# Two 8-head attention layers of a graph network put into one block of engine programs

### What is the reference?

```python
def _L2_gnn_ref(x, adj, W, a1, a2):          # layer 3: the same without the elu
    Wh = jnp.einsum('nd,hdo->hno', x, W)
    f1 = jnp.einsum('hno,ho->hn', Wh, a1)
    f2 = jnp.einsum('hno,ho->hn', Wh, a2)
    e = jax.nn.leaky_relu(f1[:, :, None] + f2[:, None, :], negative_slope=0.2)
    e = jnp.where(adj[None, :, :] > 0, e, NEG_INF)
    attention = jax.nn.softmax(e, axis=-1)
    h_prime = jnp.einsum('hnm,hmo->hno', attention, Wh)
    return jnp.transpose(jax.nn.elu(h_prime), (1, 0, 2)).reshape(x.shape[0], HEADS * OUT_DIM)
...
x = _layernorm(x + _L2_gnn_ref(x, adj, L2_gnn_W, L2_gnn_a1, L2_gnn_a2), axis=-1)
x = _layernorm(x + _L3_gnn_ref(x, adj, L3_gnn_W, L3_gnn_a), axis=-1)
```

### What does the change do?

Both layers share one set of buffers (`EightBuffers`) and one block. Each engine's program of a layer is cut into prologue, projection and attention, and they are strung together; layer 3 has no prologue of its own, its parts are called from within layer 2's attention. The last six row tiles of layer 2 are finished from within layer 3's projection (`tail`). The f1 rows go to memory in three batches, signs of unit 0 are made in both layers from projection tile 12 on (before: from tile 19), eight pairs of tiles are made ahead instead of four, the first head's values are cut in four pieces, and R is made within unit 0. Layer 3's first masks are loaded within layer 2's unit 30. Buffers of the projection lie over those of attention in another way than before, and finishing in layer 2 takes a new row tile every 8 pairs instead of 10.

```diff
-        for n, layer in enumerate(eight):
-            with ExitStack() as s:
-                heads_layer(nc, s, m, f"L{n + 2}", n, layer, layer["elu"], out)
-            m.end_stage()
+        with ExitStack() as s:
+            e = EightBuffers(nc, s, m)
+            two = eight_heads(nc, m, e, "L2", 0, eight[0], eight[0]["elu"], out, None)
+            three = eight_heads(nc, m, e, "L3", 1, eight[1], eight[1]["elu"], out, two)
+            both_heads_layers(nc, two, three)
+        m.end_stage()
...
-EARLY = GROUPS[2][0]
+BATCHES = ((0, 7), (7, 7), (14, 12))
+S_RING, W_RING = 4, 8
-    AHEAD = S_RING
+AHEAD = W_RING
-    PIECES = ((0, 4), (4, 10), (14, 12))
+    PIECES = ((0, 4), (4, 6), (10, 8), (18, 8))
-    SPREAD, LENGTH, LAG = (10, 10, 8) if elu else (8, 10, 8)
+    SPREAD, LENGTH, LAG = 8, 10, 8
+    ROWS_BACK = 12
+    signs_behind = lambda t: 0 if t < ROWS_BACK else 2 if t in (ROWS_BACK + 4, ROWS_BACK + 8) else 1
+    MOMENTS = ((0, HELD), (HELD, T)) if before else ((0, T),)
# SyncE, attention
+                if following and n == len(UNITS) - 3:
+                    for c in range(C):
+                        following.load_W(c)
+                if following and n == len(UNITS) - 2:
+                    for t in range(GROUPS[0][1]):
+                        following.load_first_mask(t)
+                if following and n == len(UNITS) - 1:
+                    following.load_y(0)
+                    following.load_y(1)
# SyncE, projection
+                k = t // 2 - 4
+                if tail and t % 2 == 0 and 0 <= k < T - HELD:
+                    tail.store(HELD + k)
+                    if HELD + k + 2 < T:
+                        tail.load_x(HELD + k + 2)
# ScalarE, projection
+                if tail and t % 2 and t // 2 < T - HELD:
+                    tail.bend(HELD + t // 2)
+                if tail and t == 15:
+                    find_deviations(1)
+                if tail and t == 16:
+                    load_exp()
+                for q in range(2):
+                    t0, cnt = BATCHES[q]
+                    if t == t0 + cnt + 3:
+                        act.wait_ge(rows_out, q + 1)
+                        act.dma_start(m.batches[q].rearrange("h (t p) -> (h t) p", p=P), turned[0:H * cnt, q])\
+                           .then_inc(rows_stored[q], 16)
+                    if t == t0 + cnt + 4:
+                        if before and q == 0:
+                            act.wait_ge(before.sign_made, len(UNITS) * T)
+                        act.wait_ge(rows_stored[q], 16)
+                        act.dma_start(f1_row[:, q, 0:cnt * P], m.batches[q][0].partition_broadcast(P))\
+                           .then_inc(f_here[q], 16)
+                if t == ROWS_BACK:
+                    act.wait_ge(f_here[0], 16)
+                for j in range(signs_until(t), signs_until(t + 1)):
+                    ...
+                    make_sign(0, j)
# ScalarE, attention
+                    if following and n == len(UNITS) - 2 and jp == 6:
+                        following.find_deviations(0)
+                        following.load_exp()
+                    if following and n == len(UNITS) - 2 and jp > 8:
+                        following.round_W(jp - 9)
+            if following:
+                for t in range(2):
+                    following.normalise_first(t)
+                for t in range(2):
+                    following.copy_xT(t)
# VectorE, projection
+                if tail and t % 2 == 0 and t // 2 < T - HELD:
+                    for s in range(3):
+                        tail.finish_step(HELD + t // 2, s)
+                if tail and t % 2 and 3 <= t < 3 + 2 * (T - HELD):
+                    for s in (8, 9):
+                        tail.finish_step(HELD + t // 2 - 1, s)
+                if tail and t == 14:
+                    find_variances(1)
+                if tail and t == 16:
+                    finish_moments(1)
+                for pair in range(signs_until(t - 1) // 2, signs_until(t) // 2):
                     select_below(0, pair)
                     select_above(0, pair)
...
+            turn_out(2)
+            for k in range(3):
+                for s in range(STEPS):
+                    cut_first(k, s)
# VectorE, attention
+                        if jp == AHEAD:
+                            for s in range(STEPS):
+                                cut_first(3, s)
+                        if jp == AHEAD + 1:
+                            make_R()
...
+                    if following and n == len(UNITS) - 2:
+                        if jp == 1:
+                            following.add_columns()
+                            following.find_variances(0)
+                        if jp == 10:
+                            following.finish_moments(0)
+                    if following and n == len(UNITS) - 1 and jp < C:
+                        following.cut_W(jp)
+            if following:
+                for t in range(2):
+                    following.cut_xT(t)
             close(len(UNITS) - 1)
# TensorE
+            elif before:
+                pe.wait_ge(before.evacuated, tiles_before[-2] + 2 * (t + 1))
...
+                    if following and n == len(UNITS) - 1 and blk == len(BLOCKS) - 1:
+                        following.turn_x(0)
+                        following.turn_x(1)
...
+        def _(dve):
+            a, b = two.vector(dve), three.vector(dve)
+            a.prologue()
+            a.projection(None)
+            a.attention(b)
+            b.projection(a)
+            b.attention(None)
```

More of the change, by code:

```diff
@@ L1156, in heads_layer @@
[L1156 to L1177, removed]
@@ L1187, in heads_layer @@
[L1187 to L1191, removed]
+    batch_of = lambda t: [q for q, (t0, cnt) in enumerate(BATCHES) if t0 <= t < t0 + cnt][0]
+    u, b, f2, R, f1 = e.u, e.b, e.f2, e.R, e.f1
+    f2_top, f2_max, top_of_head, on_diagonal, ones = e.f2_top, e.f2_max, e.top_of_head, e.on_diagonal, e.ones
@@ new lines, in eight_heads @@
+    first_mean, first_rstd, shift, work = e.first_mean, e.first_rstd, e.shift, e.work
+    turned, shifts, h_sum, mean_h = e.turned, e.shifts, e.h_sum, e.mean_h
+    f1_row, sign, below, above, parts, rden = e.f1_row, e.sign, e.below, e.above, e.parts, e.rden
+    mean, spread, squares, std, rstd = e.mean, e.spread, e.squares, e.std, e.rstd
+    late_den, late_mean, late_spread, late_squares, late_rstd, late_shift = (
+        e.late_den, e.late_mean, e.late_spread, e.late_squares, e.late_rstd, e.late_shift)
@@ L1347, in _, with gpsimd, prologue, projection @@
                 sp.wait_ge(late_stored, 16 * (LATE + 1))
[L1349 to L1356 removed]
+        run.store, run.load_x, run.load_y, run.load_W, run.load_first_mask = store, load_x, load_y, load_W, load_first_mask
+        run.prologue, run.projection, run.attention = prologue, projection, attention
+        return run
+    this.sync = sync
+    def gpsimd(pool):
+        run = EightPrograms()
+        def prologue():
+            nc.gpsimd.memset(shifts[:, 0:1], B_SHIFT).then_inc(consts_ready, 1)
+            nc.gpsimd.memset(shifts[:, 1:2], B_SHIFT - U_SHIFT).then_inc(consts_ready, 1)
+            nc.gpsimd.memset(ones[:], 1.0).then_inc(consts_ready, 1)
+            nc.gpsimd.memset(parts[:, 1, :, :, COLS:PART_ROW], 0.0).then_inc(pads_ready, 1)
+        def projection():
+            if before:
+                pool.wait_ge(before.mean_summed, 1)
             nc.gpsimd.memset(h_sum[:], 0.0).then_inc(h_summed, 1)
@@ L1361, in _ @@
                 pool.wait_ge(h_summed, t + 1)
-                nc.gpsimd.tensor_tensor(h_sum[0:rows], h_sum[0:rows], h_out[0:rows, t % 2], ALU.add).then_inc(h_summed, 1)
+                nc.gpsimd.tensor_tensor(h_sum[0:rows], h_sum[0:rows], h_out[0:rows, t % 2], ALU.add)\
+                    .then_inc(h_summed, 1)
+                if t == T - 4:
+                    if before:
+                        for p in range(2):
+                            pool.wait_ge(before.stored[p], stored_before(T, p))
+                    nc.gpsimd.memset(V[:, :, O:E], 1.0).then_inc(v_ones, 1)
@@ L1364, in _, with attention @@
+            pool.wait_ge(projected, T)
+            for p in range(2):
+                pool.wait_ge(x_stored[p], stored_before(T, p))
+                pool.wait_ge(h_stored[p], stored_before(T, p))
+            pool.wait_ge(h_summed, T + 1)
+            nc.gpsimd.memset(parts[:, 0, :, :, COLS:PART_ROW], 0.0).then_inc(pads_ready, 1)
+        def attention():
             pool.wait_ge(part, parts_made(1))
-            pool.wait_ge(h_summed, T + 1)
             nc.gpsimd.partition_all_reduce(mean_h[:], h_sum[:], P, RADD).then_inc(mean_summed, 1)
-        @block.scalar
@@ new lines, in scalar, with vector, cut_xT, keep_f @@
+        run.bend, run.find_deviations, run.load_exp, run.round_W, run.normalise_first, run.copy_xT = (
+            bend, find_deviations, load_exp, round_W, normalise_first, copy_xT)
```

(225 more changed lines are left out.)

926 lines of the change are left out of this document (409 added, 517 removed).

### What does the profiler show before the change?

How to read it: one execution, slowest core, us unless ns; L and a number is a source line. 1 busy time by engine, 2 the same in 40 slices (tenths; PEclk the granted TensorE clock), 3 DMA queues, 4 the chain that set the end, 5 groups by cost and what they waited for, 6 DMA issues and landing times. The chain is left out here.

```text
span 3363.3 us, 77900 instructions
## 1 busy us (share of the span) xinstructions
PE 3177.5 (94%) x30545; PEld 3000.4 (89%) x30545; DVE 2385.3 (71%) x5022; ACT 2030.4 (60%) x2727; POOL 297.8 (9%) x391
## 2 busy tenths in 40 slices
PE   7999999868999979899999999995899999999998
PEld 4777777658999979899999999995899999999998
DVE  3444444666777772898887777875498888688985
ACT  3222222333333335787888888883588788788885
POOL 1722222210000003000000000001300000000000
PEclk9999999889999999999999999997999999999999
DMA  6444443643111118422223443434732122444541
GB/s 207 145 126 126 131 133 113 190 145 89 52 51 56 59 45 262 142 65 92 74 99 118 173 152 141 161 135 159 229 109 73 59 99 64 187 156 153 194 164 57
DMA packets 182929, 419.35 MB, mean 125 GB/s; under 512 B 75863, under 2 KB 77969, under 8 KB 176523
## 3 DMA queue, kind: packets, MB, share of 16 engines
q1 hardware_dynamic: 149277, 354.93, 32.2%
q10 hardware_dynamic: 32430, 57.54, 4.7%
q0 software_dynamic: 960, 3.15, 0.3%
HBM read 288.40 MB, written 127.17 MB: 124 GB/s over the span
## 5 line engine op out<-in xcount | busy, mean ns | idle before, releaser
L1937 PE MATMUL L_acc<-L_parts,L_above 128*128 128x195 bf16 x10816 | 1826.1, 248 | 21.6 <-DVE L_parts L1602 20.3
L1939 PE MATMUL L_acc<-L_parts,L_below 128*128 128x195 bf16 x10816 | 1826.0, 248 | 0.0
L1404 ACT ACTIVATE L_sign<-L_f_row,L_f 128x896 int8<-128x896 f32 (+1 forms) x1664 | 1498.6, 976 | 311.4 <-DVE L_below L1536 303.4
L1937 PEld LDWEIGHTS L_acc<-L_parts,L_above 128*128 128x128 fp8e4 x10816 | 1059.9, 98 | 23.8 <-issue 11.0
L1939 PEld LDWEIGHTS L_acc<-L_parts,L_below 128*128 128x128 fp8e4 x10816 | 1059.8, 98 | 0.3
L1536 DVE TENSOR_TENSOR L_below<-L_sign,mask 128x448 int32<-128x448 int32 (+1 forms) x832 | 487.4, 587 | 89.2 <-PE L_acc L1939 72.6
L1543 DVE TENSOR_TENSOR L_above<-L_below,mask 128x448 int32<-128x448 int32 (+1 forms) x832 | 483.6, 583 | 0.9
L1557 DVE TENSOR_REDUCE L_halves<-L_acc 128x130 f32<-128x390 f32 x416 | 221.5, 558 | 207.9 <-PE L_acc L1939 207.6
L472 ACT ACTIVATE ag_maskT<-ag_pT 128x384 fp32r<-128x384 bf16 (+1 forms) x234 | 112.4, 480 | 404.4 <-PE ag_pT L513 370.4
L956 ACT ACTIVATE L1a_w_high<-L1a_weights 128x256 fp32r<-128x256 f32 x338 | 141.2, 418 | 301.2 <-PE L1a_acc L1014 293.2
L554 PE MATMUL ag_pA<-x_high,ag_maskT 128*128 128x512 f32 x676 | 287.5, 425 | 1.7 <-ACT ag_maskT L472 1.7
(11 more groups left out here) (242 smaller groups left out, 3688.3 us busy)
## 6 DMA issues: line engine op xcount, KB each, us to landing
L_parts<-parts_scratch SPq DMA_DIRECT2D x32, 2912.0 KB, 10.3
parts_scratch<-L_parts SPq DMA_DIRECT2D x16, 2912.0 KB, 11.5
ag_adj<-in_adj SPq DMA_DIRECT2D x50, 576.0 KB, 3.8
L_y_in<-y_scratch SPq DMA_DIRECT2D x52, 256.0 KB, 3.7
x_scratch<-L_x_out ACTq DMA_DIRECT2D x52, 256.0 KB, 3.9
h_scratch<-L_h_out ACTq DMA_DIRECT2D x52, 256.0 KB, 3.1
ag_adj<-in_adj SPq DMA_DIRECT2D x25, 511.5 KB, 5.5
L_f_row<-r_early_scratch SPq DMA_DIRECT2D x28, 448.0 KB, 4.2
```

The source lines that it names most:

```text
L1404: nc.scalar.activation(sign[:, at % S_RING, j % 2, 0:cnt * P // 4].bitcast(I8), f1_row[:, n % 2, 0:cnt * P], ACT.Sign, bias=f2[:, h, j:j + ...
L1937: nc.tensor.matmul(acc[:, tile % 8, 0:COLS], high[:, at % W_RING, j % 2, i * P:(i + 1) * P], parts[:, h % 2, j, 0, 0:COLS], start=j == 0, ...
L1939: last = nc.tensor.matmul(acc[:, tile % 8, 256:256 + COLS], low[:, at % W_RING, j % 2, i * P:(i + 1) * P], parts[:, h % 2, j, 1, 0:COLS], ...
```

### How long did it take before?

| | us |
|---|---|
| time, median of 3 runs | 3366.96 |
| the profiled execution's own time | 3365.09 |
| its span | 3363.3 |
| TensorE busy in the span | 3177.5 (94%) |
| VectorE busy | 2385.3 (71%) |
| ScalarE busy | 2030.4 (60%) |
| GpSimd busy | 297.8 (9%) |
| attention matmuls of the two layers (L1937, L1939) | 1826.1 and 1826.0, 248 ns each, overlapping |

### What was expected?

The prediction took the kernel, where the change acts, to be bound by TensorE except at the seams between stages. Its terms, 3367 - 40 + 4 - 6, gave near 3325 us, range 3309 to 3339.

### Faster or slower?

Run time went down by 0.86%.

The changed kernel took 3335.40 us (median of 4 runs, 3334.01 to 3338.54), the kernel before 3364.77 us on the same chip (4 runs): a ratio of 0.9914, 95% interval 0.9897 to 0.9931, some 29 us less. The profiled spans are 3333.3 us and 3363.3 us.

A forecast was written before the change was run, and what follows sets the result against it.

The forecast's parts named there:

- main cause: Boundary of layers 2 and 3: TensorE's gap of 40.0 us removed; with clock and evacuation waits the term is -40.
- the two smaller terms, +4 and -6: Layer 3's projection costs +4 us for late tiles and moments; the seam from projection to attention gains 3 us per layer, -6.
- The clock: Layer 3's first projection tile: 5.00 us at granted clock 0.50 falls to 2.92, a gain of 2.1 us.
- 2 us of waits for the evacuations: Seam of layers 2 and 3: 2 us left for evacuation waits, taken off the gain to give -40.
- The late row tiles and moments cost 4 us: Layer 3's projection: late tiles fit on VectorE, 5.8 of 6.7 us; in-order waits, table loads and second moments cost +4 us.
- The earlier f1 rows and signs gain 3 us per layer, 6 in all: Seam from projection to attention: more pairs ahead, later R, smaller pieces, less one more rows round trip; net -6 us.
- The strongest way to the other side: Projection queues lag, twelve tiles stretch 1.7 us each (20 us), rows cost 15 us or more per layer: near 3377; slower 0.03.

### Why was the prediction right, and where its terms were off?

The kernel became 29 us faster (3335.40 against 3364.77 us, ratio 0.9914, interval 0.9897 to 0.9931). The forecast was 3325 us with 3309 to 3339, which is 42 us less than before. The direction and the main cause were right. The range held with 3.6 us to spare: the two smaller terms, +4 and -6, were both too favourable, and between them they account for the 10 us by which the forecast was low.

**Main cause: TensorE's gap between the two layers is gone. Right, and sized right.** Between layer 2's last evacuation (2287.14 us) and layer 3's first projection matmul (2327.30 us) lay 40.16 us, in which TensorE did nothing but turn two tiles (2.2 us busy); in the changed kernel the first projection matmul comes 0.03 us behind the last attention matmul. With each layer in its own block again and the rest of the change kept, the kernel took 3364.57 us against 3366.22 us before (ratio 0.9993, interval 0.9983 to 1.0003): so the measured gain is the joining, with room for at most 5.7 us from the rest.

**The clock. Right.** The first projected tile took 5.00 us behind the gap, at a granted clock of 0.50; without the gap it takes 2.95 us. That stretch shows TensorE's two levels, 1.2 and 2.4 GHz: after 40 us with 2.2 us of work the first tile ran at the lower one. The Trainium skill ("TensorE: Matmul & The Clock Gate", Part 1) says that the default state is throttled and activity releases it; the trace agrees, with 0.50 in the last 10 us before 2330 us and 0.99 in the 50 us behind.

**2 us of waits for the evacuations. Wrong, and small.** None is seen: the first idle time that the timeline gives TensorE behind the seam is 0.67 us before 2295.29 us, and it ends with ScalarE's x, not with an evacuation.

**The late row tiles and moments cost 4 us. The step that failed: in the profiles they cost 8 to 10.** These are layer 2's last six row tiles, finished beside layer 3's projection, and the second set of means and deviations that layer 3 needs for them. The forecast added up busy time, VectorE 5.8 of 6.7 us per two tiles, and concluded that it fits. Busy time did not decide. In the changed kernel the chain of waits runs, tile after tile, ScalarE's copy of the turned x (0.60 us), VectorE's step cut_xT, which makes its low part (0.69), the late steps (2.0 to 2.3), the copies of f, ScalarE's copy of h (0.5 before the next can start), the next copy of the turned x: about 4.1 us against the 3.36 that TensorE needs. The late steps stood behind cut_xT, so that VectorE sat idle 18.2 us over the twelve tiles waiting for ScalarE, and then did the late steps while ScalarE waited for it. With the late tiles left out layer 3's projection took 98.56 us instead of 104.0 to 105.0: 5.4 to 6.4 us. With the same work placed ahead of cut_xT the tiles came 3.72 us apart instead of 4.00 (3.37 with no late work): order is 3.3 of the 7.5 us in this part, and how the other 4.2 divide is not shown. The second set of moments cost 3 to 4 us more: without it layer 3's projection took 101.21 us, and the three tiles around it came in 13.2 us instead of 16.1 to 17.3. Two table loads of 1.28 us, a sign and a wait for VectorE's chain of small steps stand on ScalarE ahead of the x that TensorE waits for. The Trainium skill ("ScalarE: Activation LUTs", What ACT_TABLE_LOAD costs) gives about 1.28 us for a load and about 1.38 us for a drain. The rows show the 1.28 and no drain beside it: the instruction ahead of the first load ends at 2351.26 us, the load starts at 2351.28 and ends at 2352.56, and the next instruction starts at 2352.57. TensorE's waits of 2.96 and 2.13 us behind the two loads hold the signs too. By the medians of the whole kernels the two parts come to less, 4.0 to 5.1 us without the late tiles and 2.0 to 3.1 without the second moments; these kernels were not measured beside the changed one.

**The earlier f1 rows and signs gain 3 us per layer, 6 in all. Wrong: no gain was measured.** With everything of the change but the joining, the kernel took 3364.57 us against 3366.22, between 5.7 us less and 1.0 more by the interval. In both layers the projection became 5 us longer (97.88 and 95.75 us against 92.58 and 90.71), the way from the last projection matmul to the first attention matmul 1.3 us shorter, and attention 2.4 and 2.6 us shorter. The forecast saw that ScalarE would stand for the rows and that signs would run beside the projection for longer, and priced the two too low. In layer 2 the signs' stretch and not the wait is what is new. ScalarE stood 2.72 us for the rows at its first sign before the change and 2.79 behind it, with turned tiles 6.07 and 4.94 us apart before and 6.16 and 4.96 after: the wait moved forward with the signs. The nine intervals behind it, with signs beside them, took 33.8 us instead of 30.3. With the first sign one tile later the wait went, and layer 2's projection fell from 96.63 to 92.47 us: the wait saved pays for the stretch behind it. In layer 3, with the two layers unjoined, the wait grew as well, from 2.02 to 2.50 us, and the two intervals at it took 10.8 us instead of 8.8; the other 3 us are the stretch with signs.

**The strongest way to the other side, twelve tiles stretched by 1.7 us each.** The forecast gave it as a rival, with 15 us or more for the rows in each layer beside it, to end near 3377 us. It was the right mechanism at a third of its size: in-order queues did fail to keep up, by 0.6 us per tile over twelve tiles. The rows' 15 us did not come.

**Sum.** -40.2 for the gap and -2.1 for the clock, +5.4 to 6.4 for the late tiles, +3 to 4 for the second moments, about nothing for the rows, which is -32 to -34 us; the profiled spans have -30.0. The scatter of a profile, 1 to 3 us at the front of layer 2, is of that size. What stays open is the last 2 to 4 us: late work, moments and rows share the queues, and a gain at one wait was partly lost at the next (with the late steps moved ahead, ScalarE's wait for the rows rose from 0.65 to 1.97 us).

### What carries over to other kernels?

A gap between stages in which the bottleneck engine stands idle is worth its length plus its cold start, and work put behind the next stage is not free even where busy shares say that it fits. Follow one turn of the loop through all engines with the added work in its place on each in-order queue: put it where that engine waits, not between an answer and the engine that needs it. A round trip through memory stops the in-order queue that waits for it, wherever the wait is moved to: before the change it cost ScalarE 2.72 us, behind it 2.79, and one tile more of slack made it nothing. Look for such a wait in the kernel before, too, and check its price by shifting it by one turn.

### What did the runs show of the hardware?

When the late steps were moved ahead of cut_xT, two VectorE operations with two inputs in SBUF began 0.01 to 0.4 us behind the start of a GpSimd addition and took 1.83 us instead of 0.69, and 1.67 instead of 0.75; the first, begun at 2301.07 us, ended at 2302.90, 0.55 us behind the GpSimd addition's end at 2302.35. In that kernel's listing another operation with two such inputs, which began 0.3 us ahead of GpSimd's, kept its 0.69 us, while GpSimd's took 1.54 instead of 1.30 us. The Trainium skill ("SBUF — State Buffer", Who interferes with whom) says that such an operation and a GpSimd one that reads SBUF take a shared port pair in turn, each for a whole instruction; the trace agrees to within 0.2 us. VectorE's cut_xT, which has one input in PSUM, kept its 0.69 us in the changed kernel though it ran beside the GpSimd addition (2300.82 us in 2300.37 to 2301.67). In the changed kernel the two long ones fall outside the addition and keep 0.75 and 0.69 us; a third such operation begins 0.25 us ahead of the addition's end and takes 0.80 us instead of 0.68. So the cost of an order is also what it brings side by side.
